# First norm of layer 2 moved to the expert stage; three slot buffers, later ranks, four row buffers, four buffers of the first attention's transposed input

**Trace summary.** The page is one execution under the profiler, slowest core; times in us unless marked ns, Lnnn a source line. Parts: engine busy times, 40 slices in busy tenths (PEclk is TensorE's granted clock), DMA queues, the critical chain, the costliest instruction groups (busy, mean ns, idle before and its releaser), DMA issues. The chain is left out here.

```text
span 998.5 us, 27052 instructions
## 1 busy us (share of the span) xinstructions
PE 797.7 (80%) x8254; PEld 612.2 (61%) x8254; DVE 615.0 (62%) x2813; ACT 574.5 (58%) x1456; POOL 412.9 (41%) x458
## 2 busy tenths in 40 slices
PE   5998888999971899999438888888873299999980
PEld 2565555665651688888325555555652299999980
DVE  3787878888871111211034888888874278787880
ACT  2676666777661333433135787778751168888871
POOL 3446455564653145545310133223323235555554
PEclk9999999999985899999857999999985599999995
DMA  2655234242411333433054522122000486777630
GB/s 80 240 184 144 74 68 93 61 95 61 85 47 30 113 117 112 131 98 123 19 157 148 166 66 61 36 64 64 22 14 29 138 227 207 209 210 206 196 110 0
DMA packets 117805, 107.47 MB, mean 108 GB/s; under 512 B 20949, under 2 KB 93152, under 8 KB 117707
## 3 DMA queue, kind: packets, MB, share of 16 engines
q1 hardware_dynamic: 102363, 76.43, 29.2%
q0 software_dynamic: 12768, 28.00, 7.9%
q10 hardware_dynamic: 2576, 1.87, 0.6%
HBM read 69.75 MB, written 42.75 MB: 113 GB/s over the span
## 5 line engine op out<-in xcount | busy, mean ns | idle before, releaser
L822 POOL DMA_INDIRECT scratch_paired<-c_x,c_place x64 | 62.9, 983 | 205.2 <-DVE c_x L1175 190.6
L1256 POOL DMA_INDIRECT out<-d_y,d_dest x91 | 88.3, 971 | 83.4 <-ACT d_y L1315 37.6
L623 POOL DMA_INDIRECT scratch_moe<-b_ys,b_token x80 | 77.7, 971 | 101.2 <-DVE b_ys L695 78.2
L533 POOL TENSOR_TENSOR a_prob<-a_prob,a_rinv 128x512 f32<-128x512 f32 x64 | 67.1, 1048 | 123.9 <-DVE a_rinv L497 122.0
L670 ACT ACTIVATE b_hT<-b_ps_h 128x320 f32<-128x320 f32 x128 | 55.9, 437 | 99.4 <-PE b_ps_h L648 88.4
L1281 PE MATMUL d_ps_h<-d_xsT,d_w 128*128 128x128 f32 x728 | 98.6, 279 | 0.1
L1291 PE MATMUL d_ps_y<-d_w_mine,d_hT 128*128 128x128 f32 x728 | 96.6, 276 | 0.0
L1281 PEld LDWEIGHTS d_ps_h<-d_xsT,d_w 128*128 128x128 f32 x728 | 90.0, 195 | 0.6 <-issue 0.4
L1291 PEld LDWEIGHTS d_ps_y<-d_w_mine,d_hT 128*128 128x128 f32 x728 | 89.2, 193 | 0.0
L658 PE MATMUL b_ps_y<-b_w,b_hT 128*128 128x128 f32 x640 | 75.6, 277 | 0.7 <-issue 0.6
L658 PEld LDWEIGHTS b_ps_y<-b_w,b_hT 128*128 128x128 f32 x640 | 72.7, 192 | 4.4 <-ACT b_hT L670 2.6
(11 more groups left out here) (229 smaller groups left out, 1960.9 us busy)
## 6 DMA issues: line engine op xcount, KB each, us to landing
d_w<-scratch_w_pairs SPq DMA_DIRECT2D x91, 256.0 KB
b_w<-in_w SPq DMA_DIRECT2D x32, 256.0 KB
d_xs<-scratch_paired SPq DMA_DIRECT2D x91, 65.5 KB
scratch_slots<-a_zeros POOLq DMA_DIRECT2D x8, 645.0 KB, 4.0
b_xs<-scratch_slots SPq DMA_DIRECT2D x16, 322.5 KB
a_xT<-in_xT SPq DMA_DIRECT2D x16, 256.0 KB
a_kexp<-a_kT SPq DMA_DIRECT2D x128, 32.0 KB
scratch_moe<-a_zeros POOLq DMA_DIRECT2D x8, 512.0 KB, 3.9
```

What stands on the lines that cost most here:

```text
L533: nc.gpsimd.tensor_tensor(e, e, rinv[t][:, :].rearrange("p (h a) -> p h a", a=1) .to_broadcast([P, H0, WIN]), ALU.mult).then_inc(sem["a_no ...
L623: pool.indirect_dma_start(dram["moe"], bass.IndirectOffsetOnAxis(token[par][:, t:t + 1], 0), ys[par][:, t, :], None, bounds_check=NT * P - ...
L822: pool.indirect_dma_start(dram["paired"], bass.IndirectOffsetOnAxis(place[q][:, u:u + 1], 0), x3[q][:, u, :], None).then_inc(sem[f"c_scatt ...
L1256: pool.indirect_dma_start(out_rows, bass.IndirectOffsetOnAxis(dest[m % LATE][:, 0:1], 0), y[m % LATE][:, :], None, bounds_check=NT * P - 1 ...
```

**Timings so far.**

| what | us |
|---|---|
| time, median of 3 | 1005.42 |
| the profiled execution's own time | 1000.28 |
| its span in the trace | 998.5 |
| PE busy in the span | 797.7 |
| VectorE (DVE) busy | 615.0 |
| ScalarE (ACT) busy | 574.5 |
| GpSimd (POOL) busy | 412.9 |
| start of the last indirect write of the expert phase | 492.59 |
| first instructions of the second attention | 502.27 |
| its first transposes on PE | 513.32 |

**Task.**

```python
x = L0_attn_x                                             # (16, 512, 128)
x = _layernorm(x + L0_attn(x))     # 8 heads, band of +-15 tokens, with biases
x = _layernorm(x + L0_ffn(x))      # 16 experts, the top 1, capacity 640 each, width 512, gelu
x = _layernorm(x + L1_attn(x))     # 1 head, 64 wide, causal
x = _layernorm(x + L1_ffn(x))      # 8 experts, the top 2, width 256, silu
# L0_ffn: a token whose rank within its expert is 640 or more is dropped: its L0_ffn(x) is 0
```

**Modification.** The expert phase now finishes the layer: the slot row carries a second extra column, the gate weight; VectorE adds weight times expert row to the slot's own row, takes the statistics and an inverse square root by shifts and three Newton steps, ScalarE normalises, and GpSimd writes the result over the token's row of x1. The array moe, its zeroing and its loads are gone. A dropped token has no slot and keeps its row in x1; the first attention stores for each token what the variance of its row in x1 counts for (1 minus the epsilon for a kept token), and the second attention multiplies all rows of x1 on GpSimd with the scale computed from that, once for all sequences. There the residual, the statistics, the Newton steps and the normalisation of that norm are gone from VectorE and ScalarE. The rank matmuls and the code behind them come one step later and use another PSUM bank; the rows to be scattered have four buffers in place of two, the slots three, the transposed input of the first attention four with loads two sequences ahead. All loops of the first three phases are unrolled.

```diff
-ROW0 = C + 1
+ROW0 = C + 2
...
+def steps(eng, body, lag):
+
+    for n in range(NT + lag + 1):
+        body(n // UNROLL, n % UNROLL)
...
+    xT = [sb(f"xT{i}", [P, SEQP]) for i in range(4)]
...
+        load_xT(1)
...
+            if t == 0 and lagged(it, s, -8):
+                wait(sp, sem["a_v_ps"], TPS * (b - 1))
+                load_xT(b + 2)
...
+                pe.wait_ge(sem[f"a_xT_in{(b + 1) % 4}"], 16 * ((b + 1) // 4 + ((b + 1) % 4 > 0)))
+                project(p_k, wk, b + 1, sem["a_k_ps"])
...
+                dve.wait_ge(sem["a_total"], bb + 1)
+                nc.vector.reciprocal(y[q][:, :, C + 1], total)
+                dve.wait_ge(sem["a_var_less"], bb + 1)
+                nc.vector.scalar_tensor_tensor(over[:, :], rank, float(CAP), var_less[q][:, :], ALU.is_ge, ALU.mult)\
+                    .then_inc(sem["a_over"], 1)
+                dve.wait_ge(sem["a_over"], bb + 1)
+                nc.vector.tensor_scalar(x1_var[q][:, :], over[:, :], -1.0, 1.0 - EPS, ALU.mult, ALU.add)
...
+                nc.vector.tensor_tensor(half, var, rstd, ALU.mult).then_inc(sem["a_var_std"], 1)
+                dve.wait_ge(sem["a_var_std"], bb + 1)
+                nc.vector.tensor_tensor(square, half, rstd, ALU.mult).then_inc(sem["a_var_one"], 1)
+                dve.wait_ge(sem["a_var_one"], bb + 1)
+                nc.vector.tensor_scalar(var_less[q][:, :], square, -1.0, 1.0 - EPS, ALU.mult, ALU.add)\
+                    .then_inc(sem["a_var_less"], 1)
...
-            if isinstance(it, int) and it == 1:
-                nc.gpsimd.dma_start(moe_flat[s], zeros[:, 0:8 * C]).then_inc(sem["moe_zeroed"], 16)
...
+    xs = [sb(f"xs{i}", [P, NCAP, ROW0]) for i in range(3)]
...
+    res = [sb(f"res{i}", [P, NCAP, C]) for i in range(2)]
+    x2 = [sb(f"x2{i}", [P, NCAP, C]) for i in range(2)]
...
+        for e in range(E0):
+            body(e // 2, e % 2, e == 0, e == E0 - 1)
...
+            if e + 1 < E0:
+                sp.dma_start(xs[(e + 1) % 3][:, :, :], slots[e + 1]).then_inc(sem[f"b_xs_in{(e + 1) % 3}"], 16)
             sp.dma_start(w1[par][:, :], dram["w1_0"][e]).then_inc(sem[f"b_w1_in{par}"], 16)
             sp.dma_start(w2[par][:, :, :], w2_rows[e]).then_inc(sem[f"b_w2_in{par}"], 16)
 
+        sp.dma_start(xs[0][:, :, :], slots[0]).then_inc(sem["b_xs_in0"], 16)
         load(0, 0)
...
             if not last:
                 wait(sp, sem["b_y_ps"], e)
                 wait(sp, sem["b_token"], e)
+                wait(sp, sem["b_res"], NCAP * e)
                 load(e + 1, 1 - par)
...
-            wait_apart(pool, sem["b_ys_sb"], 2 * e + 2)
...
-                pool.indirect_dma_start(dram["moe"], bass.IndirectOffsetOnAxis(token[par][:, t:t + 1], 0),
-                                        ys[par][:, t, :], None, bounds_check=NT * P - 1, oob_is_err=False)\
-                    .then_inc(sem[f"b_ys_out{par}"], 16)
+                wait_apart(pool, sem["b_x2"], NCAP * e + t + 1)
+                pool.indirect_dma_start(dram["x1"], bass.IndirectOffsetOnAxis(token[par][:, t:t + 1], 0),
+                                        x2[par][:, t, :], None, bounds_check=NT * P - 1, oob_is_err=False)\
+                    .then_inc(sem[f"b_x2_out{par}"], 16)
...
-            wait(pe, sem["b_ys_sb"], 2 * e)
+            wait(pe, sem["b_res"], NCAP * e)
...
+        def normalise(e, par, rounds):
+            act.wait_ge(sem["b_shift"], e + 1)
+            wait(act, sem[f"b_x2_out{par}"], 16 * NCAP * rounds)
+            for t in range(NCAP):
+                nc.scalar.activation(x2[par][:, t, :], res[par][:, t, :], ACT.Identity, bias=shift[par][:, t:t + 1],
+                                     scale=rstd[par][:, t:t + 1]).then_inc(sem["b_x2"], 1)
+
...
+            if not first:
+                normalise(e - 1, 1 - par, it - 1 + par)
+            if last:
+                normalise(e, par, it)
...
-            nc.vector.tensor_copy(ys[par][:, 0:4, :].rearrange("p t c -> p (t c)"), p_y[0][:, :]).then_inc(sem["b_ys_sb"], 1)
-            nc.vector.tensor_copy(ys[par][:, 4, :], p_y[1][:, 0:C]).then_inc(sem["b_ys_sb"], 1)
+            wait(dve, sem["b_x2"], NCAP * (e - 1))
+            for t in range(NCAP):
+                nc.vector.scalar_tensor_tensor(res[par][:, t, :], p_y[t // 4][:, P * (t % 4):P * (t % 4) + P],
+                                               xs[e % 3][:, t, C + 1:C + 2], xs[e % 3][:, t, 0:C], ALU.mult, ALU.add)\
+                    .then_inc(sem["b_res"], 1)
+            for t in range(NCAP):
+                wait_apart(dve, sem["b_res"], NCAP * e + t + 1)
+                nc.vector.bn_stats(st[:, t, :], res[par][:, t, :]).then_inc(sem["b_bn"], 1)
+            for t in range(NCAP):
+                wait_apart(dve, sem["b_bn"], NCAP * e + t + 1)
+                nc.vector.bn_aggr(mv[:, t, :], st[:, t, :]).then_inc(sem["b_mv"], 1)
+            steps = [0]
+
+            def then(ins):
+
+                steps[0] += 1
+                ins.then_inc(sem["b_newton"], 1)
+                dve.wait_ge(sem["b_newton"], 12 * e + steps[0])
+
+            r = rstd[par][:, :]
+            dve.wait_ge(sem["b_mv"], NCAP * (e + 1))
+            then(nc.vector.tensor_scalar(var[:, :], mv[:, :, 1], EPS, None, ALU.add))
+            then(nc.vector.tensor_scalar(half_bits[:, :], var[:, :].bitcast(U32), 1, None, ALU.logical_shift_right))
+            then(nc.vector.tensor_scalar(r.bitcast(U32), half_bits[:, :], -1.0, float(0x5f3759df), ALU.mult, ALU.add))
+            for _ in range(3):
+                then(nc.vector.scalar_tensor_tensor(square[:, :], r, -0.5, r, ALU.mult, ALU.mult))
+                then(nc.vector.tensor_tensor(part[:, :], square[:, :], var[:, :], ALU.mult))
+                then(nc.vector.scalar_tensor_tensor(r, part[:, :], 1.5, r, ALU.add, ALU.mult))
+            nc.vector.scalar_tensor_tensor(shift[par][:, :], mv[:, :, 0], -1.0, r, ALU.mult, ALU.mult)\
+                .then_inc(sem["b_shift"], 1)
...
+    x1_var = sb("x1_var", [P, NSEQ, TPS])
+    rescale = [sb(f"rescale{i}", [P, NSEQ, TPS]) for i in range(4)]
...
-    x3 = [sb(f"x3{i}", [P, TPS, ROWP]) for i in range(2)]
+    x3 = [sb(f"x3{i}", [P, TPS, ROWP]) for i in range(4)]
...
-            sp.dma_start(moe[par][:, :, :], moe_rows[b]).then_inc(sem[f"c_x1_in{par}"], 16)
-
+
+        sp.dma_start(x1_var[:, :, :], dram["weight_of"].rearrange("b p t -> p b t")).then_inc(sem["c_x1_var_in"], 16)
...
-            if t == 0 and lagged(it, s, 12):
-                bb, q = b - 3, 1 - par
-                wait_apart(pool, sem["c_place"], bb + 1)
+            if t == 1 and lagged(it, s, -3):
+                q = 1 - par
+                if isinstance(it, int) and b == -1:
+                    pool.wait_ge(sem["c_rescale"], 1)
+                pool.wait_ge(sem[f"c_x1_in{q}"], 16 * (it + 1 + par))
+                wait(pool, sem["c_x2T_ps"], b)
+                wait(pool, sem["c_res2"], TPS * b)
+                scale = rescale[3][:, b + 1, :]
+                nc.gpsimd.tensor_tensor(x2[q][:, :, :], x1[q][:, :, :],
+                                        scale.rearrange("p (t a) -> p t a", a=1).to_broadcast([P, TPS, C]), ALU.mult)\
+                    .then_inc(sem["c_x2"], 1)
+            if t == 1 and lagged(it, s, 13):
+                bb, q = b - 3, (b - 3) % 4
+                pool.wait_ge(sem["c_place"], bb + 1)
                 for u in range(TPS):
                     pool.indirect_dma_start(dram["paired"], bass.IndirectOffsetOnAxis(place[q][:, u:u + 1], 0),
                                             x3[q][:, u, :], None).then_inc(sem[f"c_scatter_out{q}"], 16)
...
-            if t == 3 and lagged(it, s, 11):
-                bb = b - 2
...
+            if t == 3 and lagged(it, s, 11):
+                bb = b - 2
+                pe.wait_ge(sem["c_hot"], bb + 1)
+                wait(pe, sem["c_x2T_sb"], min(b + 2, NSEQ))
+                out = p_x[:, 0:TPS * NPAIR]
...
+        act.wait_ge(sem["c_x1_var_in"], 16)
+        nc.scalar.activation(rescale[0][:, :, :], x1_var[:, :, :], ACT.Ln, bias=eps[:, 0:1]).then_inc(sem["c_ln1"], 1)
+        act.wait_ge(sem["c_ln1"], 1)
+        nc.scalar.activation(rescale[1][:, :, :], rescale[0][:, :, :], ACT.Exp, scale=-0.5).then_inc(sem["c_guess1"], 1)
...
-            if t == 1 and lagged(it, s, -3):
-                guess(0, b + 2)
...
-                second_norm(par, (2, 3))
-            if t == 2 and lagged(it, s, -2):
-                act.wait_ge(sem["c_shift1"], b + 2)
-                wait(act, sem["c_x2T_ps"], b)
-                wait(act, sem["c_res2"], TPS * b)
-                for u in range(TPS):
-                    nc.scalar.activation(x2[1 - par][:, u, :], res1[:, u, :], ACT.Identity, bias=ln[0][:, 5, u:u + 1],
-                                         scale=ln[0][:, 4, u:u + 1]).then_inc(sem["c_x2"], 1)
+                second_norm((b - 2) % 4, (2, 3))
...
+        dve.wait_ge(sem["c_guess1"], 1)
```

(72 more changed lines are left out.)

124 lines of the change are left out of this document (40 added, 84 removed).

**Predicted.** The prediction took PE, at 12.0 us per sequence, as the second attention's nearest bound and PE as the expert stage's bound. It summed -27 - 3 + 5 - 6 + 1 = -30 us to 975 us, 8 times in 10 between 956 and 993.

**Effect.** Run time went down by 0.8%.

The changed kernel takes 1000.5 us (median of 17 runs, 987.25 to 1007.13), the kernel before 1004.87 us in the same rounds (17 runs, 997.79 to 1008.96). The ratio is 0.992, 95% interval 0.9896 to 0.9945: faster by 0.8%, where 3% was forecast. The ratio leaves out the changed kernel's five slowest runs (1003.10 us and more), while the medians of all runs differ by 4.4 us, or 0.4%. The changed kernel's runs spread over 20 us, and the mean granted PE clock of each run goes with it: 0.914 in the run of 987.25 us, 0.904 in that of 996.46, 0.887 in that of 1007.13.

A forecast was written before the change was run, and what follows sets the result against it.

The forecast's parts named there:

- 27 of its 30 us: Second attention, steady sequences: 16 x 1.7 = 27 us less, out of 30 us less for the whole kernel.
- VectorE at 8.8 us and PE at 12.0 as the nearest bound: Second attention, per sequence after the change: PE's 12.0 us nearest bound, VectorE 8.8; 12.8 us expected rather than 12.0.
- the 3.1 of the forecast: Second attention: residual, statistics and one of two Newton chains leave VectorE, together some 45 us, or 3.1 per sequence.
- the 11.9 that the forecast started from: Second attention before the change, 520 to 730 us: VectorE busy for 11.9 us of a sequence of about 14.5.
- The forecast's own way to the other side: PE's order and issue gaps pace second attention, nothing saved; expert tail and first attention's extras show: about 1012 us; slower 0.04.
- plus 5 us: Expert stage: new norm, about 6 us per expert, hidden behind PE except for the last expert before the closing barrier.
- minus 3 us: Second attention's start, 11 us up to PE's first transposes: loses part of the same chain, about 3 us.
- plus 1 us: Second attention's end: later ranks lengthen the last drain by about 1 us.
- Minus 6 us: First attention: loading two sequences ahead removes PE's 11.7 us wait for transposed input; small VectorE operations and other waits offset part.

**Why the prediction was wrong.**

**The main cause.** The forecast took 27 of its 30 us out of the second attention, because the engine that seemed to hold PE back, VectorE, lost a fifth of its busy time there (12.5 to 10.2 us per sequence). The step that failed is "VectorE at 8.8 us and PE at 12.0 as the nearest bound", so 12.8 us for a sequence of 14.5. Measured at full clock the steady sequence is 14.19 us after and 14.25 before. Over the stage that is under 1 us, and the first three sequences, while the stage fills, are 3.7 us shorter together: some 4 us, not 27. The work that was taken away had stood where VectorE would otherwise wait: its wait for PE's scores grew from 0.6 to 2.8 us per sequence, 2.2 of the 2.3 us that it got lighter by. (It got lighter by 2.3 and not by the 3.1 of the forecast, to 10.2 and not to 8.8: the 11.9 that the forecast started from is a mean over the stage's first sequences too, and one of VectorE's instructions takes 0.79 us in place of 0.15 while the multiplication runs that GpSimd took over.)

The pace there goes with a circle of hand-overs, in which every engine waits in its program order: PE's scores, VectorE's row maximum, ScalarE's exponential and then its copy of the transposed probabilities, PE's product with the values and the next scores. Work in this circle, or work that delays one of its steps, counts; the rest falls into waits. Three runs show it. With the row maximum left out, 1.5 us of VectorE's busy time per sequence, the sequence fell to 13.3 us, the clock stayed up, and the kernel took 975 us, by chance the time that was forecast for the change. With the norm's VectorE work put back on dummy tiles, 2.5 us of busy time per sequence, the one steady sequence at full clock grew by only 0.8 us. With the rank work at its old place and the norm moved, the steady sequence was 14.6 us, longer than before the change: moving the norm alone gained nothing there. PE's idle time per sequence was 2.5 us before and 2.4 after; only its reason changed, from 0.8 us each for the normalised rows and the one-hot rows plus 0.7 for the transposed probabilities to 1.9 us for the transposed probabilities. The forecast's own way to the other side, that PE's own order and issue gaps set this stage's pace, had the outcome of the stage nearly right, but not the reason: without the row maximum PE's program is the same, and the sequence is 0.9 us shorter. What holds the 13.3 us that are left is open.

The Trainium skill (Perfetto Trace Analysis, section Identifying the Most-Contended Engine) says to optimise the most-contended engine first, which it finds by occupancy, and for PE by its throughput against the peak and the busy share of the weight loads. Before the change that was VectorE, 172.84 of 210 us, where PE's weight loads were busy for 118.49. Taking a fifth off VectorE left the steady sequence as it was, and taking its row maximum away shortened it: the rule named the engine, but not which of its work to take. The Trainium skill (Perfetto Trace Analysis, section Roofline) says that a kernel with low utilisation of both matmuls and HBM is bound by latency, by stalls and dependencies. The trace fits that reading, though 118.49 of 210 us is not very low: the DMA share is 0.27, and a hand-over taken out was what helped.

**PE's clock was no term of the sum at all.** After the change PE falls to its lower clock level for stretches of the second attention, three of them in the profiled execution, which cost 18 us there. In the profiled execution before the change it was 1.00 in every steady sequence. With one small matmul more per step on constants, 64 in all, the granted clock was 0.99 from 560 to 740 us, the stage took 273.6 us in place of 290.5, and the kernel took 991.53 us, a ratio to before of 0.987 in place of 0.992. So some 5 us of a usual run (an estimate from the two ratios, whose intervals overlap), and 18 of the profiled one, the slowest, went to the clock. The 17 runs of the changed kernel bear it out, in which the time falls almost run by run as the mean clock rises, from 1007.13 us at 0.887 to 987.25 at 0.914. In the changed kernel's steady sequences no wait of PE is longer than 1.2 us. The Trainium skill (TensorE: Matmul & The Clock Gate, section A second HAM failure mode: psum-queue depth-cycling) describes a kernel whose many short idle times between groups of matmuls let the clock swing between its two levels; the trace agrees, with a granted clock of 0.50 or 1.00 in the pieces of 5 us and mixtures only where one gives way to the other. What exactly tips it is not shown: the kernel before had the same idle time per sequence, and its clock stayed up. That VectorE got lighter is not enough of a reason, since with its work put back on dummy tiles the clock fell in every steady sequence but the first, to means of 0.65 to 0.80.

**What was right.** The experts: plus 5 us was forecast for the norm of the last expert before the barrier, and the stage is 5.4 us longer, with PE still busy for 144.56 of 145 us; 5.2 of it lie where they were forecast, between the end of the last expert's matmuls and the next phase (21.8 us in place of 16.5). The start of the second attention: minus 3 us was forecast, and from its first instruction to the first projection it is 9.15 us in place of 12.81, 3.7 less. Its end: plus 1 us, and from the last projection to the next phase it is 53.4 in place of 52.5.

**Right in size, not in reason.** Minus 6 us was forecast for the first attention because PE waited 11.7 us in 220 for its transposed input. The phase is 10.6 us shorter in the profiled pair (more than the forecast, and of one execution each), and in four executions of its four-buffer form the experts begin 6.7 to 10.6 us before the 324.25 us of the kernel before. But with two buffers and the old time of loading put back, PE waits 3.1 us for that input in 220, and the phase is as short. Those waits stood outside what sets the pace, and the gain comes from something else in the change. Of the 10.6 us of the profiled pair, 3.8 lie in the two sequences from 64.91 to 101.88 us, with most of the zeroing's traffic, and 5.9 in the two from 118.48 to 157.80, in one of which the granted clock was 0.91. With the zeroing put back the phase ended 1.4 us later than in another kernel with the same first phase on the same chip, and by single sequences it cost 2.2; where the rest comes from is open.

**The sum, with measured terms.** First attention -10.6, experts +5.4, start of the second attention -3.7, its first three sequences -3.7, the other twelve without the 18 us of the clock -0.4, its end +0.9: -12 us; with the first attention as short as in the other executions (-6.7 to -9.1), -8 to -11. The fastest runs, 987.25 after and 997.79 before, differ by 10.5. The medians differ by 4.4; with the small matmul more per step, which holds the clock, the median is 11.6 us below that of before in the same rounds (991.53 and 1003.15).

**What to carry to other kernels.**

When no engine of a stage is full, its busy times say little about what a lighter engine will bring: follow the hand-overs, and ask whether the work to be removed stands between two of them in the circle that sets the pace; if not, it turns into waiting. Count what each engine waits for per round before and after, in sum: a wait that vanishes and comes back under another name is a sign that the circle has not moved. A change can leave PE no faster and its granted clock lower, as here, without any long wait of PE; so read the granted clock in pieces of a few microseconds before and after, and test with a filler.

**What the runs showed of the hardware.**

A matmul that computes nothing of use made a kernel faster, by some 5 us (ratio to before 0.987 in place of 0.992, with overlapping intervals): the granted clock stayed at 0.99 between 560 and 740 us, where it was 0.85 in the profiled execution without it. A sequence at a mean clock of 0.66 took 18.57 us in place of 14.19. PE at the lower level was busy for 5.00 of 5 us, so that a row of PE at full busy time can be a row of PE at half speed. And a VectorE addition over 128x32 took 0.78 or 0.79 us in place of 0.15 each time it started during GpSimd's multiplication of 128x512, and ended with it; whether this lengthens the sequence was not tried.
